# Four graph layers in one launch: leaky relu as a maximum on VectorE, one wide product for maxima and key terms, folded weights and edges first

## The chip, the cores and the metric

One Trainium2 chip, all 8 cores. Each core works on one graph of the batch (1024 nodes, 128 features) and shares nothing with the others. The metric is the device time of the slowest core, in microseconds (us). A core has five engines with instruction streams of their own: PE (TensorE, products into PSUM), DVE (VectorE), ACT (ScalarE), POOL (GpSimd) and SP (SyncE, which only issues transfers here). They wait for one another through semaphores.

## The reference, cut to what matters

```python
h = maximum(layernorm(x), 0); x = x + gnn0(h, adj, ...)   # 3 rounds of A.T @ (h W_l) and a GRU cell
h = maximum(layernorm(x), 0); x = x + gnn1(h, adj, ...)   # 8-head masked attention
h = maximum(layernorm(x), 0); x = x + elu(mask * gat(h, adj, W2, a2))
h = maximum(layernorm(x), 0); x = x + relu(gat(h, adj, W3, a3))

def gat(h, adj, W, a):
    Wh = h @ W
    f1, f2 = Wh @ a[:128], Wh @ a[128:]
    e = leaky_relu(f1[:, None] + f2[None, :], 0.2)
    return softmax(where(adj > 0, e, NEG_BIG), axis=-1) @ Wh
```

In the two graph attention layers (k = 0 and k = 1) a query node i has a term f1[i], a key node j a term f2[j]. The largest score of a query's row is leaky_relu(f1[i] + largest f2 of its neighbours); it is subtracted ahead of the exponential.

## The kernel before, in words

Nodes are cut into 8 tiles of 128 (T = 8) and into two halves of 512. Every instruction of every engine is written out by hand in program order, with semaphore waits; no planner moves anything. PSUM has 8 banks of 128x512 float32.

**Start.** SP issues x in two halves, then the 8 tiles of adj (512 KB each) into 8 staging buffers, then two packs of weights, then the 8 tiles of the transposed adj, each into the staging buffer that the earlier tile has left (`stage_used`). ACT issues one pack of weights. DVE normalises x, step by step for both halves together (`normalise`, L376; its steps are `normalise_steps`, L347: statistics, aggregation, variance, then a wait for POOL's `rstd` of L287, then `xn`). It then writes `hs` (L389) and makes, tile by tile, the matrix `edge01` (L399) and its complement `noedge` (L400). PE folds weight products (L817), transposes `xn` (L810), multiplies the state gates (L837), and sums over neighbours (L848), where each tile of `edge01` takes part in products of a high and a low part of `hs`. PE's state gates wait for the folded weights to be copied out of PSUM (L660), which ACT does behind `h_hi` (L656) and `hT` (L649). The GRU steps begin on DVE at L420, behind all 16 staging instructions. POOL makes `noedge_t` (L296) from the transposed tiles, fills constants (L304), and computes the power of -1/2 (L287) in each norm.

**Attention** (L908 to L977) sits between and is not touched. Its score of a 128x512 block is two products into one bank: an identity times `noedge_t` (L964), then 99 rows of keys and queries (L966).

**Graph attention layers.** For each k: PE transposes the normalised features, forms f2 over all 128 partitions (`f2_of`), f1 (`f1_of`, which ends in four narrow products, `less_rows`, L1046), then the projected states and their columns f1, f2 (L1084). ACT copies out the f1 rows (L749), the columns `fcol` (L740) and the states `wh` (L744). DVE finds the largest f2 of each row's neighbours (L539, 8 tiles), and `maxima` (L542) turns four tiles of them into the row maximum cut into three bfloat16 parts. PE transposes these (L1110), ACT copies them out as 12 rows (L760). Keep-warm products (L803) are placed ahead of the transposition.

The loop then takes 16 steps u (2 halves of queries times 8 key tiles). PE: identity times `noedge_t` (L1103) and four narrow products of 12 rows that subtract the maxima (L1046); DVE: `exponent` (L559), bank + column + relu row; ACT: `relu` (L755) ahead of it and the exponential (L782) behind it; PE: 8 instructions that multiply the probabilities with the states (L1131). Up to u = 7 the scores use two banks and are issued two steps ahead, then four banks and up to four steps ahead. In steps 0, 2 and 3 DVE does one more tile of row maxima, at step 4 the second `maxima`.

Of the kernel before, what the change touches and what calls it, by code (L numbers as in the profile page):

```python
# [7 lines left out]
ACT = mybir.ActivationFunctionType  # L8
ALU = mybir.AluOpType
# [24 lines left out]
RELUS_AHEAD = 4  # L34

# [19 lines left out]
def build(nc, x, adj, adj_t, nodemask, gru_pack, fold_pack, late_pack, out):  # L55
    with ExitStack() as ctx:
# [30 lines left out]
        top_parts = sb("top_parts", [P, 2, PARTS * TH], BF16)  # L87
        top_row = sb("top_row", [PARTS * TH, 2, P], BF16)
# [59 lines left out]
        f1row = qp[:, 0:2, :].rearrange("p a n -> p (a n)").bitcast(F32)  # L148
        gy, gp = work[:, 0:YBUFS, :], work[:, YBUFS:YBUFS + GBUFS, :]
# [16 lines left out]
        def sums(k, half):  # L166
# [9 lines left out]
        CONSTS, FILLS = 4, 6  # L176
# [9 lines left out]
                 "small less_one top_ready top_psum toprow_ready gscore_ready relu_ready arg_ready gprob_ready "  # L186
# [89 lines left out]
        def _(pool):  # L276
# [29 lines left out]

            deviations(0, 1)
# [4 lines left out]
            for h in range(2):  # L312
                pool.wait_ge(S["norm_ready"], 2 * T + (h + 1) * TH)
                x_h = xs[:, h * TH:(h + 1) * TH, :]
                pool.tensor_scalar(x_h, x_h, 1.0, None, ALU.subtract).then_inc(S["less_one"], 1)
            deviations(0, 1)

        @block.vector
        def _(dve):
# [27 lines left out]
            def normalise_steps(h, summed=False):  # L347
# [6 lines left out]
                if not summed:  # L354
                    if not norms[0]:
                        dve.wait_ge(x_in[h], 16)
# [29 lines left out]
            normalise(0, 1)  # L386
            for h in range(2):
# [8 lines left out]
            for t in range(T):  # L396
# [137 lines left out]
            for k in range(2):  # L534
# [7 lines left out]
                def maxima(half):  # L542
# [3 lines left out]
                    part = [top_parts[:, half, p * TH:(p + 1) * TH] for p in range(PARTS)]  # L546
# [12 lines left out]
                def exponent(u):  # L559
# [82 lines left out]
        def _(act):  # L642
# [549 lines left out]
```

## Time and profile before

| | |
|---|---|
| median of 3 runs | 343.33 us (341.49 to 343.99) |
| the profiled execution's own time | 343.73 us |
| its span on the slowest core (core 5) | 341.7 us |
| spans of the other cores | 336.7 to 341.6 us |
| PE busy | 305.4 us, 89% |
| DVE busy | 213.0 us, 62% |
| ACT busy | 153.2 us, 45% |
| POOL busy | 52.3 us, 15% |

The span runs from the first to the last instruction of a core. PE is the engine that is nearly always busy, but a busy PE is not one at its peak: products are pipelined, keep-warm products count as busy, and the granted clock of PE (1.00 is 2.4 GHz, 0.50 is 1.2 GHz) changes over the span. In the first 38 us and at the start of each graph attention layer, PE waits for chains over other engines.

### The profile page before, as it was taken

The numbers are of one execution on the slowest core, as the hardware profiler recorded it, in microseconds if no ns is written. First come the engines' busy times: TensorE is split into PE (matmuls) and PEld (weight loads), VectorE is DVE, ScalarE is ACT, GpSimd is POOL, SyncE is SP. The second block draws the span as 40 slices with busy tenths as digits, with TensorE's granted clock in tenths as the row PEclk, the third lists the DMA queues.
The fourth block names the chain that finished last, engine by engine and source line by source line (L and its number), as shares of the span: only waits on it lengthen the run. The fifth ranks groups of instructions, "written<-read, shape, count | busy, mean of one in ns | idle before, by whom it ended". The sixth has DMA issues, their size and how long they took to land.

```text
span 341.7 us, 4272 instructions; the slowest of 8 cores (336.7 to 341.7 us)
## 1 busy us (share of the span) xinstructions
PE 305.4 (89%) x1537; PEld 141.3 (41%) x1537; DVE 213.0 (62%) x450; ACT 153.2 (45%) x286; POOL 52.3 (15%) x31
## 2 busy tenths in 40 slices
PE   7589899996938589999999899999899999998995
PEld 2234344444512033323332332222464577754674
DVE  0792707257549948835893987432067867759762
ACT  1213526142440006566555555567303858237770
POOL 0208999801110000000000000000013000110000
PEclk9879999996966559999999999999989899999999
DMA  6999100000069800000000000000000000000000
GB/s 168 340 324 344 72 0 0 0 3 0 15 135 121 98 3 0 0 2 1 0 2 1 17 2 0 1 17 15 3 0 0 3 0 2 0 0 2 1 33 31
DMA packets 6116, 15.01 MB, mean 44 GB/s; under 512 B 1472, under 2 KB 1472, under 8 KB 6096
## 3 DMA queue, kind: packets, MB, share of 16 engines
q1 hardware_dynamic: 5856, 13.89, 16.2%
q10 hardware_dynamic: 144, 0.66, 0.9%
q0 software_dynamic: 96, 0.20, 0.2%
q8 instruction: 12, 0.20, 0.2%
q14 instruction: 8, 0.07, 0.1%
HBM read 10.63 MB, written 0.52 MB: 33 GB/s over the span
## 4 chain that ended last, share of the span: by engine, by line
PE 73%; DVE 10%; ACT 6%; issue 5%; DMA 3%; POOL 1%; SPq 1%; DVEq 0%; ACTq 0%
PE banks L1131 10%; PE banks L977 9%; PE banks L964 8%; PE banks L966 8%; PE banks L908 7%; PE banks L848 6%; PE banks L1046 3%; PE banks L803 3%; PE banks L837 3%; DMA xs<-in_x 2%; PE banks L1103 2%; PE banks L1051 2%; PE banks L858 2%; PE banks L860 2%; PE banks L859 2%
## 5 line engine op out<-in xcount | busy, mean ns | idle before, releaser
L712 ACT ACTIVATE work<-banks 128x512 f32<-128x512 f32 x128 | 68.0, 600 | 76.8 <-PE banks L966 76.8
L463 DVE CUSTOM_DVE_ANT_0 junk<-banks,noedge 128x1024 bf16<-128x1024 f32 x64 | 76.9, 1223 | 19.9 <-PE banks L908 17.5
L908 PE MATMUL banks<-k_rows,q_rows 96*128 96x512 bf16 x128 | 43.2, 436 | 9.1 <-DMA k_rows<-kp 5.8
L964 PE MATMUL banks<-noedge_t,identb_s 128*128 128x512 bf16 x128 | 49.1, 383 | 0.4 <-ACT work L712 0.4
L966 PE MATMUL banks<-q_rows,k_rows 99*128 99x512 bf16 x128 | 48.8, 382 | 0.0
L287 POOL TENSOR_TENSOR rstd<-var,minus_half 128x4 f32<-128x4 f32 x8 | 8.1, 1016 | 225.4 <-DVE var L367 225.4
L1131 PE MATMUL banks<-wh,work 128*128 128x129 f32 x256 | 36.0, 290 | 0.1
L977 PE MATMUL banks<-work,vp 128*32 128x512 f32 x256 | 33.8, 605 | 0.0
L1131 PEld LDWEIGHTS banks<-wh,work 128*128 128x128 f32 x256 | 31.4, 197 | 2.7 <-issue 0.6
L565 DVE SCALAR_TENSOR_TENSOR work<-banks,fcol,work 128x512 f32<-128x512 f32 x32 | 23.4, 748 | 10.0 <-PE banks L1046 9.9
L908 PEld LDWEIGHTS banks<-k_rows,q_rows 96*128 96x128 bf16 x128 | 11.4, 104 | 38.5 <-issue 19.2
L782 ACT ACTIVATE work<-work 128x512 f32<-128x512 f32 x32 | 19.9, 621 | 10.9 <-DVE work L565 5.7
L964 PEld LDWEIGHTS banks<-noedge_t,identb_s 128*128 128x128 bf16 x128 | 12.5, 98 | 26.9 <-ACT work L712 12.2
L755 ACT ACTIVATE work<-qp,fcol 128x512 f32<-128x512 f32 x32 | 22.6, 711 | 0.2
L848 PE MATMUL banks<-edge,h_parts 128*128 128x512 f16 x96 | 22.0, 379 | 0.6 <-ACT h_parts L666 0.6
L539 DVE CUSTOM_DVE_ANT_0 junk<-banks,noedge 128x1024 bf16<-128x1024 f32 x16 | 19.0, 1218 | 4.5 <-PE banks L1051 4.5
L803 PE MATMUL banks<-edge 128*128 128x512 f16 x70 | 19.4, 435 | 0.0
L478 DVE RECIPROCAL rl<-banks 128x512 f32<-128x512 f32 x3 | 10.1, 3357 | 13.5 <-PE banks L916 13.5
L966 PEld LDWEIGHTS banks<-q_rows,k_rows 99*128 99x128 bf16 x128 | 12.7, 99 | 12.1 <-issue 0.9
L296 POOL TENSOR_SCALAR noedge_t<-stage 128x1024 bf16<-128x1024 int32 x4 | 14.9, 3714 | 14.2 <-DMA stage<-in_adj_t 13.9
L420 DVE SCALAR_TENSOR_TENSOR work<-banks,gru_s,work 128x512 f32<-128x512 f32 x6 | 4.5, 750 | 18.3 <-ACT work L672 18.3
L837 PE MATMUL banks<-hT,gru_s 128*128 128x512 f32 x24 | 13.0, 675 | 3.3 <-ACT q_rows L660 3.3
(148 smaller groups left out, 355.7 us busy)
## 6 DMA issues: line engine op xcount, KB each, us to landing
stage<-in_adj SPq DMA_DIRECT2D x4, 512.0 KB, 10.2
k_rows<-in_adj SPq DMA_DIRECT2D x4, 512.0 KB, 13.8
stage<-in_adj_t SPq DMA_DIRECT2D x4, 512.0 KB, 10.1
k_rows<-in_adj_t SPq DMA_DIRECT2D x4, 512.0 KB, 10.7
q_rows<-qp SPq DMA_DIRECT2D x6, 192.0 KB, 6.5
k_rows<-kp SPq DMA_DIRECT2D x6, 192.0 KB, 12.4
late_s<-in_late_pack SPq DMA_DIRECT2D x1, 647.0 KB, 14.8
gru_s<-in_gru_pack ACTq DMA_DIRECT2D x1, 643.0 KB, 8.2
```

The source lines that it names most:

```text
L463: v.tensor_tensor_reduce(junk[:, n % 2, :], two_banks(bank), noedge[:, t, :], 1.0, LOWEST, ALU.add, ALU.max, rowmax[:, hp, a * T + t:a * T ...
L565: v.scalar_tensor_tensor(out=y, in0=psum[:, score_bank(u), :], scalar=fcol[:, u % T, 2:3], in1=y, op0=ALU.add, op1=ALU.add).then_inc(S["ar ...
L712: a.activation(work[:, n % PROBS, :], psum[:, 4 + n % 3, :], ACT.Exp).then_inc(S["prob_ready"], 1)
L755: a.activation(gy[:, u % YBUFS, :], f1row[:, halves[u // T]], ACT.Relu, bias=fcol[:, u % T, 1:2]).then_inc(S["relu_ready"], 1)
L803: mm(psum[:, bank, :], source[:, 0:P], source[:, 0:HALF], start=True, stop=True)
L837: mm(psum[:, 4 + 2 * gate + h, :], whh_s[:, gate * D:(gate + 1) * D], hT[:, halves[h]], start=True, stop=False)
L848: last = mm(psum[:, 2 + h, :], m[:, s * P:(s + 1) * P], edge01[:, s, halves[h]], start=(m is h_hi and s == 0), stop=(m is h_lo and s == T ...
L908: last = mm(psum[:, bank + h, :], q_rows[0:ROWS, 2 * hp + a, t * P:(t + 1) * P], k_rows[0:ROWS, 2 * hp + a, halves[h]], start=True, stop=True)
L964: mm(psum[:, 4 + n % 3, :], identb_s[:], noedge_t[:, kt, (j % 2) * HALF:(j % 2 + 1) * HALF], start=True, stop=False)
L966: mm(psum[:, 4 + n % 3, :], k_rows[0:ROWS + PARTS, 2 * hp + j // 2, kt * P:(kt + 1) * P], q_rows[0:ROWS + PARTS, 2 * hp + j // 2, (j % 2) ...
L977: last = mm(psum[SLOT * j:SLOT * (j + 1), 7, :], vp[:, kt, 2 * hp + j // 2, :], work[:, (4 * n + j) % PROBS, :], start=(kt == 0), stop=(kt ...
L1131: last = mm(o[:, i // 2, i % 2, 0:D + 1], gp[:, u % GBUFS, i * P:(i + 1) * P], wh[:, t, 0:D + 1], start=(t == 0 and i % 2 == 0), stop=(t = ...
```

## The change

1. At the start, ACT copies the folded weights first, then `hT`, then `h_hi`. DVE runs the first three norm steps for half 0 and then for half 1, and finishes half 0 (with its `hs`) before half 1. DVE makes all eight tiles of `edge01` and only then all eight of `noedge`, so that the staging buffers are left later.
2. In the graph attention layers ACT's 32 `relu` instructions go. DVE's instruction of step u becomes max(f1 row, column) + bank, the column being -0.8 f2. The key term f2 now has to come through the bank: POOL cuts it into three bfloat16 parts (`cut_keys`, four linked instructions), PE brings the parts of all tiles into rows (`columns_to_rows`, 8 small products), ACT copies them out (2 instructions of 3x512). The maxima come through 4 small products and one copy of 3x512, where it was one transposition and a copy of 12x128.
3. PE's four narrow products of 12 rows a step become one product of 128 rows by 512 columns (maxima, key terms and zero rows). The zeros and ones of its operands are five new fills on POOL.
4. In each layer PE forms the projected states (`states`) ahead of f1, ACT copies all columns ahead of the f1 rows, and PE waits for the parts of the keys ahead of its keep-warm products. Three small scalings of columns take the place of two on ACT, for each k.

```diff
@@ POOL, fills
+            for dst, value in ((left_rows[:], 0.0), (right_rows[:], 0.0), (left_rows[0:PARTS, :], -1.0),
+                               *((right_rows[at:at + PARTS, :, :], 1.0) for at in KEY_AT)):
+                pool.wait_ge(filled_s, filled)
+                pool.memset(dst, value).then_inc(filled_s, 1)
+                filled += 1
+            pool.wait_ge(filled_s, filled)
...
+            def cut_keys(k):
+                part = [key_parts[:, :, p] for p in range(PARTS)]
+                pool.wait_ge(S["fcol_saved"], WH_BANKS * (k + 1))
+                if k:
+                    pool.wait_ge(S["keys_psum"], k)
+                link(pool.tensor_copy(part[0], fcol[:, :, 2]))
+                link(pool.tensor_tensor(key_rest[:], fcol[:, :, 2], part[0], ALU.subtract))
+                link(pool.tensor_copy(part[1], key_rest[:]))
+                pool.tensor_tensor(part[2], key_rest[:], part[1], ALU.subtract).then_inc(S["keyparts_ready"], 1)
+                pool.wait_ge(S["keyparts_ready"], k + 1)
+
+            pool.wait_ge(S["less_one"], 2)
+            cut_keys(0)
             deviations(0, 1)
+            pool.wait_ge(S["rstd_ready"], norms[0])
+            cut_keys(1)
@@ DVE, start
-            normalise(0, 1)
-            for h in range(2):
+            staggered = [normalise_steps(h) for h in range(2)]
+            for steps in staggered:
+                for _ in range(NORM_FIRST):
+                    next(steps)
+            for h, steps in enumerate(staggered):
+                next(steps, None)
                 dve.wait_ge(S["norm_ready"], TH * (h + 1))
                 v.tensor_scalar(hs[:, halves[h]], flat(xn, h), 0.0, H_SCALE, ALU.max, ALU.mult).then_inc(S["hs_ready"], 1)
...
                 v.tensor_scalar(edge01[:, t, :], stage[k], 0.0, None, ALU.not_equal).then_inc(edge_ready, 1)
-                v.tensor_scalar(noedge[:, t, :], stage[k], 0.0, NO_EDGE, ALU.is_le, ALU.mult).then_inc(stage_used[k], 1)
...
+            for t in range(T):
+                v.tensor_scalar(noedge[:, t, :], stage[t], 0.0, NO_EDGE, ALU.is_le, ALU.mult).then_inc(stage_used[t], 1)
@@ DVE, step u
-                    dve.wait_ge(S["relu_ready"], k * STEPS + u + 1)
-                    y = gy[:, u % YBUFS, :]
-                    v.scalar_tensor_tensor(out=y, in0=psum[:, score_bank(u), :], scalar=fcol[:, u % T, 2:3], in1=y,
-                                           op0=ALU.add, op1=ALU.add).then_inc(S["arg_ready"], 1)
+                    v.scalar_tensor_tensor(out=gy[:, u % YBUFS, :], in0=f1row[:, halves[u // T]], scalar=fcol[:, u % T, 1:2],
+                                           in1=psum[:, score_bank(u), :], op0=ALU.max, op1=ALU.add).then_inc(S["arg_ready"], 1)
@@ ACT, start
+            act.wait_ge(wfold_psum, 1)
+            for l in range(LAYERS):
+                a.copy(wfold_s[:, l, :], psum[:, 4 + l, 0:3 * D]).then_inc(wfold_ready, 1)
+            turn_in(0)
             for h in range(2):
                 act.wait_ge(S["hs_ready"], h + 1)
                 a.copy(h_hi[:, halves[h]], hs[:, halves[h]]).then_inc(S["hi_ready"], 1)
-            turn_in(0)
-            act.wait_ge(wfold_psum, 1)
-            for l in range(LAYERS):
-                a.copy(wfold_s[:, l, :], psum[:, 4 + l, 0:3 * D]).then_inc(wfold_ready, 1)
@@ ACT, graph layers
+                def key_rows(h):
+                    act.wait_ge(S["keys_psum"], k + 1)
+                    at = KEY_AT[h]
+                    a.copy(left_rows[at:at + PARTS, halves[h]], psum[at:at + PARTS, bank_a[k][1], :]).then_inc(S["keyrow_ready"], 1)
                 def top_rows(half):
                     act.wait_ge(S["top_psum"], 2 * k + half + 1)
+                    a.copy(right_rows[0:PARTS, half, :], psum[0:PARTS, bank_a[k][1], :]).then_inc(S["toprow_ready"], 1)
+                if k == 0:
+                    turn_in(2, bank_a[0])
+                else:
+                    f1_rows(0)
+                    turn_in(3, bank_a[1], (1,))
+                for b in range(WH_BANKS):
                     columns(b)
+                for h in range(k, 2):
+                    f1_rows(h)
                 for b in range(WH_BANKS):
                     states(b)
+                for h in range(2):
+                    key_rows(h)
                 top_rows(0)
@@ PE, graph layers
+                def columns_to_rows(parts, at):
+                    for i in range(TH):
+                        last = mm(psum[at:at + PARTS, a_banks[1], i * P:(i + 1) * P], parts[:, i, :], identb_s[:], start=True, stop=True)
+                    return last
...
-                    less_rows(b, top_row[:, half, :]).then_inc(S["gscore_ready"], 1)
+                    mm(psum[:, b, :], left_rows[:, t * P:(t + 1) * P], right_rows[:, half, :], start=False, stop=True
+                       ).then_inc(S["gscore_ready"], 1)
...
+                pe.wait_ge(S["keyparts_ready"], k + 1)
+                for h in range(2):
+                    last = columns_to_rows(key_parts[:, h * TH:(h + 1) * TH, :], KEY_AT[h])
+                last.then_inc(S["keys_psum"], 1)
+                pe.wait_ge(S["f1_ready"], 2 * (k + 1))
                 keep_warm(WARM_MAXIMA, score_bank(0))
+                pe.wait_ge(filled_s, ROW_FILLS)
                 top_rows(0)
```

## Rows read from the trace of the kernel before

**Rows 1.** Chain of waits, core 5, start: start us, us, what.
```profile
16.83 1.14 ACT q_rows L660 x3
18.02 5.43 PE banks L837 x8
23.45 6.47 PE banks L848 x30
```
**Rows 2.** Windows, core 5: PE, PEld, DVE, ACT, POOL busy, PEclk, DMA share, GB/s.
```profile
12.00:14.00 2.00, 1.39 (x6) 0.81 (x6) 1.79 (x7) 0.00 (x0) 1.16 (x2) 1.00 1.03 334
...
18.00:20.00 2.00, 1.98 (x3) 0.95 (x4) 2.00 (x4) 0.00 (x0) 0.00 (x0) 0.50 1.01 340
...
22.00:23.00 1.00, 1.00 (x4) 0.47 (x3) 1.00 (x3) 0.00 (x0) 0.00 (x0) 1.00 0.92 281
```
**Rows 3.** Timeline, core 5, start of layer k = 0.
```profile
263.22 2.05 PE L1084 MATMUL banks<-late_s,hT 128*128 128x131 f32 x16
...
265.80 1.14 ACT L744 COPY wh<-banks 128x384 f32<-128x384 f32 x3
...
267.56 0.26 ACT L760 COPY top_row<-banks 12x128 bf16<-12x128 bf16 x1
...
268.62 0.75 DVE L565 SCALAR_TENSOR_TENSOR work<-banks,fcol,work 128x512 f32<-128x512 f32 x1 [0.23 <-PE banks L1046]
```
**Rows 4.** Timeline, weight loads, core 5: one step of the loop, then the next.
```profile
283.82 0.10 PEld L1103 LDWEIGHTS banks<-noedge_t,identb_s 128*128 128x128 bf16 x1
...
284.24 0.22 PEld L1046 LDWEIGHTS banks<-top_row,select_s 12*128 12x128 bf16 x4 [0.32 <-issue]
...
284.56 0.97 PEld L1131 LDWEIGHTS banks<-wh,work 128*128 128x128 f32 x8
```
**Rows 5.** Timeline, core 5, start: start, us, instructions, [idle before <-releaser].
```profile
7.91 0.87 DVE L358 BATCH_NORM_STATS2 stats<-xs 128x6 f32<-128x128 f32 x4 [7.91 <-DMA xs<-in_x]
...
8.95 2.20 PE L817 MATMUL banks<-gru_s 128*128 128x384 f32 x6 [1.39 <-DMA gru_s<-in_gru_pack]
...
9.55 0.87 DVE L358 BATCH_NORM_STATS2 stats<-xs 128x6 f32<-128x128 f32 x4 [0.76 <-DMA xs<-in_x]
...
12.21 2.13 DVE L373 TENSOR_SCALAR xn<-xs,mv,rstd 128x128 f32<-128x128 f32 x8 [1.04 <-POOL rstd L287]
...
15.76 1.08 ACT L649 ACTIVATE hT<-banks 128x512 f32<-128x512 f32 x2
...
25.55 0.69 DVE L400 TENSOR_SCALAR noedge<-k_rows 128x1024 bf16<-128x1024 int32 x1
...
32.86 0.75 DVE L420 SCALAR_TENSOR_TENSOR work<-banks,gru_s,work 128x512 f32<-128x512 f32 x1 [6.61 <-ACT work L672]
```
**Rows 6.** Timeline, POOL: a small fill, a long fill, two powers.
```profile
1.19 0.10 POOL L290 MEMSET minus_half<- 128x8 f32 x1
...
59.60 6.92 POOL L304 MEMSET k_rows<- 32x8192 bf16 x1
...
254.64 2.02 POOL L287 TENSOR_TENSOR rstd<-var,minus_half 128x4 f32<-128x4 f32 x2 [159.18 <-DVE var L367]
```
**Rows 7.** The late adj tiles in their buffers: issue times, and time to landing.
```profile
L245 SPq DMA_DIRECT2D k_rows<-in_adj x4: 759/792/1217, 5.0 to 7.5; - x4
...
DMA to landing us min/median/max: 10.3/12.0/14.8
```
**Rows 8.** Timeline, core 5, start of layer k = 1.
```profile
305.66 0.59 ACT L749 COPY qp<-banks 128x512 f32<-128x512 f32 x1 [1.92 <-PE banks L1046]
...
310.48 0.22 PE L1110 MATMUL banks<-identb_s,top_parts 128*12 128x128 bf16 x1 [0.92 <-DVE top_parts L557]
```
**Rows 9.** Timeline, PE, core 5: scores of the attention between.
```profile
225.17 0.38 PE L964 MATMUL banks<-noedge_t,identb_s 128*128 128x512 bf16 x1
225.39 0.38 PE L966 MATMUL banks<-q_rows,k_rows 99*128 99x512 bf16 x1
225.70 1.07 PE L977 MATMUL banks<-work,vp 128*32 128x512 f32 x8
```

More of the change, by code:

```diff
@@ L33 @@
 STEPS = 2 * T
-RELUS_AHEAD = 4
 TOP_AT = 5
@@ L86, in build @@
         alone_row = sb("alone_row", [TH, 2, P], BF16)
-        top_parts = sb("top_parts", [P, 2, PARTS * TH], BF16)
-        top_row = sb("top_row", [PARTS * TH, 2, P], BF16)
+        top_parts = sb("top_parts", [P, 2, TH, PARTS], BF16)
+        key_parts = sb("key_parts", [P, T, PARTS], BF16)
+        key_rest = sb("key_rest", [P, T])
+        left_rows = sb("left_rows", [P, N], BF16)
+        right_rows = sb("right_rows", [P, 2, HALF], BF16)
         mask_s = sb("mask_s", [P, T])
@@ L185, in build @@
                  "wh_psum wh_ready f2_ready f1_psum f1_ready fcol_saved alone_ready alone_psum alone_saved "
-                 "small less_one top_ready top_psum toprow_ready gscore_ready relu_ready arg_ready gprob_ready "
+                 "small less_one top_ready top_psum toprow_ready key_link keyparts_ready keys_psum keyrow_ready gscore_ready arg_ready gprob_ready "
                  "gpv_step gout_ready elu_out result_ready mask_in divided ctx_in rcp_ready spread_ready last_divided wo_ready gfold_ready").split()
@@ L354, in normalise_steps @@
                 if not summed:
-                    if not norms[0]:
+                    if norms[0] < 2:
                         dve.wait_ge(x_in[h], 16)
@@ L545, in maxima @@
                     c = slice(half * TH, (half + 1) * TH)
-                    part = [top_parts[:, half, p * TH:(p + 1) * TH] for p in range(PARTS)]
+                    part = [top_parts[:, half, :, p] for p in range(PARTS)]
                     dve.wait_ge(S["rowmax_done"], k * T + (half + 1) * TH)
@@ L683, in _ @@
                 a.copy(warep_s[:, k, 1, :], psum[:, 6 + k, P:2 * P]).then_inc(S["gfold_ready"], 1)
-                a.activation(gw_s[:, k, D:D + 2], psum[:, 6 + k, 2 * P:2 * P + 2], ACT.Copy, scale=1.0 - SLOPE
-                             ).then_inc(S["gfold_ready"], 1)
-                a.activation(gw_s[:, k, D + 2:D + 3], psum[:, 6 + k, 2 * P + 1:2 * P + 2], ACT.Copy, scale=SLOPE
-                             ).then_inc(S["gfold_ready"], 1)
+                for c, of, scale in ((0, 0, 1.0 - SLOPE), (1, 1, SLOPE - 1.0), (2, 1, 1.0)):
+                    a.activation(gw_s[:, k, D + c:D + c + 1], psum[:, 6 + k, 2 * P + of:2 * P + of + 1], ACT.Copy, scale=scale
+                                 ).then_inc(S["gfold_ready"], 1)
             turn_in(1)
@@ L727, in _ @@
             for k in range(2):
-                turn_in(2 + k, bank_a[k], (0, 1) if k == 0 else (1,))
                 def projected(b):
@@ L784, in _ @@
                         top_rows(1)
-                    if u + RELUS_AHEAD < STEPS:
-                        relu(u + RELUS_AHEAD)
                     if k == 0 and u == T + 5:
@@ L1062, in f1_of, with states @@
                     less_rows(f1_bank[h], alone_row[:, h, :]).then_inc(S["f1_psum"], 1)
+                def states():
+                    for t in range(T):
+                        b = wh_banks[k][t // PER_BANK]
+                        last = mm(psum[:, b, t % PER_BANK * WEXT:(t % PER_BANK + 1) * WEXT], hT[:, t * P:(t + 1) * P],
+                                  gw_s[:, k, :], start=True, stop=True)
+                        if t % PER_BANK == PER_BANK - 1 or t == T - 1:
+                            last.then_inc(S["wh_psum"], 1)
                 if k == 0:
@@ L1067, in _ @@
                         f2_of(h)
+                    states()
                     for h in range(2):
@@ L1078, in _ @@
                     f2_of(1)
+                    states()
                     f1_of(1)
-                for t in range(T):
-                    b = wh_banks[k][t // PER_BANK]
-                    last = mm(psum[:, b, t % PER_BANK * WEXT:(t % PER_BANK + 1) * WEXT], hT[:, t * P:(t + 1) * P],
-                              gw_s[:, k, :], start=True, stop=True)
-                    if t % PER_BANK == PER_BANK - 1 or t == T - 1:
-                        last.then_inc(S["wh_psum"], 1)
-                pe.wait_ge(S["f1_ready"], 2 * (k + 1))
+                def columns_to_rows(parts, at):
+                    for i in range(TH):
+                        last = mm(psum[at:at + PARTS, a_banks[1], i * P:(i + 1) * P], parts[:, i, :], identb_s[:], start=True, stop=True)
+                    return last
                 def gat_scores(u):
```

41 lines of the change are left out of this document (17 added, 24 removed).

## The prediction

> **What bounds it now.** I read the windows of the span first, then the chain of waits, then the timeline of the start and of the two graph attention layers. The chain runs through PE almost everywhere, so what the change moves on other engines counts only where PE waits for them. That is so in three places.
> At the start PE's state gates wait until 18.02 for the folded weights, the last thing that ACT copies there; then come 5.43 us for 8 gate products [rows 1], many of them at the slow clock: the granted clock is 1.00 at 12 to 14, 0.50 (1.2 GHz) at 18 to 20 and 1.00 again at 22 [rows 2].
> At the entry of each graph layer PE waits for the first maxima, until the first exponent at 268.62 in k = 0 [rows 3].
> In the loops PE is full from step 5 on: a step takes 1.63 us, of which the states' 8 products take 0.88 [rows 4]. Up to step 5 DVE is the bound: its exponents, three tiles of row maxima and the second `maxima` stand end to end.
>
> **The start.** Half 0 of x lands at 7.91 and half 1 at 9.55, but `xn` waits for both and begins at 12.21, 0.27 us a tile [rows 5]. Staggered, DVE has finished half 1's three steps at about 9.55 + 0.87 + 0.63 = 11.05; half 0's power, 1.01 us (half of 2.02) [rows 6], is back before that. So `xn` of half 0 ends at 12.15, and that of half 1, behind an `hs` of 0.38, at 13.65. PE's fold ends at 11.15 [rows 5]; its three copies, 1.14 us, end at 12.45. `hT`, 0.54 each [rows 5], follows at 13.1 for half 0 and 14.6 for half 1. The gates start at 13.15 instead of 18.02. At the full clock a float32 product of 512 columns takes 0.43, eight end at 16.55, and the low part of `hs` is ready by then. Edges come every 0.6 us, PE takes 4 x 0.216 = 0.86 per tile (30 products in 6.47) [rows 1], so DVE does not bound. The last tile of adj lands at 7.5 + 14.8 = 22.3 [rows 7]; PE wants it 6.0 us after it starts summing, at 22.6 or later.
> The clock decides the rest. It now falls just before 15, after a gap and a few transpositions, and is back at 21.5, 3.5 us after PE resumed. PE will resume before that fall, which need not prevent it. I take the fall at 14.9 and the return 3.5 us on, as quick as it now is after PE resumes: half of 3.5 is lost, 1.7. The sum over neighbours then starts at 18.25 instead of 23.45: **-5.2**.
> Bounds: low as long as now (6.6 us, 3.3 lost) gives -3.6. No fall gives -6.9; but DVE's first GRU step, wanted at 32.86 - 6.9 = 25.95 [rows 5], would stand behind the complements, which end not at 26.2 but at 22.3 + 0.7 + 8 x 0.6 = 27.8. ACT's next copies wait for that step, and I let most of the delay count: -5.5. In my own case DVE is wanted at 27.65 and free at 27.8, so the complements just hide.
> What else moves: the staging buffers come free 5 to 7 us later, and SP's 8 transfers of the transposed adj wait for them; but the two weight packs keep the transfers busy until about 25.6, so POOL's first tile comes at 27.1 to 27.5 instead of 27.07. POOL's five new fills, 1024 elements each, cost 0.85 each by the fill of 8192 in 6.92 [rows 6]: POOL is done at 71 instead of 66.7 and is wanted at 79. Nothing. ACT's extra scalings run beside PE's keep-warm products. Nothing. Attention moves earlier as a whole, since none of its transfers hangs on absolute time.
>
> **The entries.** k = 0: the 16 projections (2.05) [rows 3] go ahead of f1, so the second f1 row copy ends at 265.8, about 1.9 later. On ACT the states (1.14) [rows 3], two key copies and one maxima copy stand behind it. A copy of 12x128 takes 0.26 [rows 3] and one of 128x512 takes 0.59 [rows 8]; I price by width, 0.52 to 0.58 for 3x512. The keys end at 267.9 and the maxima at 268.8, where their copy now ends at 267.82. On PE the keep-warm products (9 x 0.216) wait for the f1 rows and end at 267.8, so both engines allow the same time. The identity product is already done, one wide product with its 0.4 of latency follows, and the first exponent is at 269.2: **+0.6**. k = 1: the transposition at 310.48 waits for DVE's maxima [rows 8], and the keep-warm ends at 310.15, before it. Four small products and the wider copy make **+0.2**.
> `cut_keys` on POOL: its columns are saved at 262.65 (k = 0) and 306.5 (k = 1), and PE wants the parts at 265.2 and 307.95. Slack: 2.5 and 1.45. No row shows its operations. From below, a fill of 8 elements is 0.10; from above, a power on 4 elements is 1.01 [rows 6], 2.0 on 8 if its price is per element. A cast or subtraction is nearer to the fill, having no power in it; with 0.2 for each hand-over I take 0.35 x 4 = 1.4: nothing. At 1.2 each it costs 2.3 + 3.4 = 5.7, since PE's keep-warm and the maxima stand behind that wait.
>
> **The loops.** From the identity's load to the narrow ones is 0.42, from those to the states' 0.32 [rows 4]: 0.11 ahead of the identity and 0.1 at each of the two changes. In the attention the wide second product follows after 0.22, and the float32 ones after 0.31 [rows 9]. So a step becomes 0.11 + 0.22 + 0.31 + 0.88 = 1.52: -0.11 in each of steps 7 to 11, and -0.5 at step 6, where three pairs are issued in a row. Step 5's probabilities come 0.3 earlier, as ACT has no `relu` in the way. In all -1.4 a layer. Steps 0 to 4 stay bound by DVE, whose instruction keeps its form (one bank, one row, one column); its new wait on the exponential eight steps back was ACT's before and is long met. ACT's 32 `relu` were beside PE's work: nothing. Layers: 0.6 + 0.2 - 2 x 1.4 = **-2.0**.
> The Trainium skill, TensorE: Matmul & The Clock Gate (Back-to-back issue gap), puts a warm product at N/2.4 ns plus 2.5: four of 128 columns take 223 ns, one of 512 takes 216. By that alone the wide product would save 0.2 us over all 32 steps. The narrow group occupies 320 ns here [rows 4], which is why the sum does not go by it.
>
> **Sum.** -5.2 - 2.0 = -7.2: the profiled 343.7 becomes 336.5. The median of the runs is 0.4 lower, so **336.1**.
>
> **Rivals.**
> The clock at the start stays low as long as now: 343.3 - 3.6 - 2.0 = 337.7. For it: the gap after the fold remains. Chance 0.13.
> It never falls: 343.3 - 5.5 - 2.0 = 335.8. For it: less idle time ahead of 14.9. Chance 0.10.
> An identity product is followed by its gap whatever comes next here: a step stays at 1.63 and only the 0.3 at step 5 is left, in all 343.3 - 5.2 + 0.8 - 0.6 = 338.3. Rows 9 speak against it. Chance 0.08. The page's rule would come out near the same time.
> The start gives nothing, because the sum over neighbours waits for tiles of adj: 341.3. The landing times [rows 7] speak against it. Chance 0.05.
> **Slower: POOL's cut.** If each instruction costs as a power does per element, 2.0 + 0.2, a cut takes 8.8: 6.3 + 7.35 on the path, 349.8. It decides from (2.5 + 1.45 + 7.2) / 8 = 1.4 us an instruction on. Chance 0.05, and 0.05 for 1.2 each (341.8).
>
> **Numbers.** The forecast has 0.54, with a range of its own of 334 to 338.5: 0.5 for each entry, 0.7 for the loops, 1 for how the clock falls on the slowest core. 333 to 341 takes in all but the slow cuts. A change of about 1%, 3.4 us, is what measurement can tell from none: faster is below 339.9. The forecast and the first three rivals hold 0.85, of which I give 0.83 to faster; same 0.11, slower 0.06.
>
> **What would show it.** Right: gates starting near 13.2 and the sum over neighbours near 18; loop steps of 1.52; the time from `hT` to the first exponent of k = 0 longer by 0.6. Wrong: PE idle ahead of the key products, which is POOL too slow; edges later than PE's products; DVE's first GRU step held by the complements for over 1 us; a clock of 0.50 beyond 19.

## The result: faster by 2.7%, and the profile after

The changed kernel takes 334.55 us (median of 4 runs, 332.52 to 335.18) beside 343.66 us of the kernel before in the same comparison (341.49 to 344.90): ratio 0.9731, 95% interval 0.9665 to 0.9797. The forecast was 336.1 with a range of 333 to 341. Some executions run in a slower state, in which the cores of one die show a lower clock; all times and ratios here are of the other executions. The profiled execution took 335.18 us; its span is 332.9 us on the slowest core, core 2, the others 326.3 to 329.6. Busy time by engine (us, share of the span, instructions), then the granted clock by slice:

```profile
PE 296.5 (89%) x1451; PEld 137.8 (41%) x1469; DVE 214.1 (64%) x450; ACT 139.3 (42%) x260; POOL 59.0 (18%) x44
...
PEclk9999899995967559999999999999979999999999
```

Since cores differ by up to 6.6 us, I compare the mean over 8 cores of the moment at which a marked instruction starts (for "end", finishes):

| moment, mean of 8 cores, us | before | after | moved by |
|---|---|---|---|
| first gate product | 17.3 | 13.3 | -4.1 |
| first product of the sum over neighbours | 22.6 | 16.7 | -5.9 |
| states of layer 1 cut into parts (ACT, `h_hi`) | 40.0 | 35.0 | -5.0 |
| the attention's output projection starts | 247.0 | 242.3 | -4.8 |
| first exponent, k = 0 | 266.1 | 262.1 | -4.0 |
| end of the last states' products, k = 0 | 292.2 | 285.1 | -7.0 |
| first exponent, k = 1 | 308.2 | 301.8 | -6.4 |
| end of the last states' products, k = 1 | 334.5 | 324.9 | -9.6 |

So the start gives 5.0, the two entries cost 0.75 and 0.7 (0.68 before rounding), and the two loops give 3.0 and 3.2 on the mean core.

**The start.** Windows of core 2 (columns as in Rows 2):

```profile
12.00:14.00 2.00, 1.61 (x7) 0.92 (x7) 1.93 (x8) 0.91 (x3) 0.13 (x1) 1.00 0.96 307
14.00:16.00 2.00, 2.00 (x6) 0.87 (x5) 1.86 (x6) 1.56 (x3) 0.00 (x0) 1.00 0.98 350
...
18.00:20.00 2.00, 2.00 (x11) 0.90 (x10) 1.47 (x3) 0.00 (x0) 0.00 (x0) 1.00 0.94 303
...
32.00:36.00 4.00, 4.00 (x10) 1.77 (x9) 1.44 (x2) 1.22 (x2) 3.92 (x2) 0.60 0.93 286
```

The clock is 1.00 where it was 0.50 [rows 2]; on this core it falls later, at 32 to 36. The timeline of ACT and then of PE shows the new order: the folded weights' copies first, `hT` in halves behind them, the gates at 13.74:

```profile
11.01 1.24 ACT L698 COPY q_rows<-banks 128x384 f32<-128x384 f32 x3 [8.55 <-PE banks L852]
12.45 0.60 ACT L691 ACTIVATE hT<-banks 128x512 f32<-128x512 f32 x1 [0.20 <-PE banks L845]
...
13.74 0.60 PE L872 MATMUL banks<-hT,gru_s 128*128 128x512 f32 x1
```

In the chain of waits of the same core (start, us, what) the last tile of adj lands at 22.26, its edges take 0.69, and then the complements stand on the path until the first GRU step on DVE at 28.12:

```profile
6.92 15.34 DMA k_rows<-in_adj
22.28 0.69 DVE edge L438
22.97 3.67 DVE noedge L446 x7
...
28.12 0.76 DVE work L460
...
32.10 1.71 PE banks L894 x2
33.81 1.63 PE banks L895 x2
```

Products that take 0.86 a pair in the next GRU layer of this core take 1.63 and 1.71 a pair here, at the lower clock.

**The loops.** PE's weight loads in the steady part of k = 0, core 2:

```profile
278.57 0.10 PEld L1144 LDWEIGHTS banks<-noedge_t,identb_s 128*128 128x128 bf16 x1
278.68 0.10 PEld L1148 LDWEIGHTS banks<-right_rows,left_rows 128*128 128x128 bf16 x1
278.90 1.08 PEld L1180 LDWEIGHTS banks<-wh,work 128*128 128x128 f32 x8
279.89 0.10 PEld L1144 LDWEIGHTS banks<-noedge_t,identb_s 128*128 128x128 bf16 x1
```

From identity to identity is 1.32 us, where it was 1.63. The load of the identity is followed by that of the wide product after 0.11 instead of 0.42, and no load waits [rows 4].

**The entries.** ACT and PE before the first exponent of k = 0, core 2:

```profile
262.20 1.14 ACT L783 COPY wh<-banks 128x384 f32<-128x384 f32 x3
263.36 1.18 ACT L794 CAST left_rows<-banks 3x512 bf16<-3x512 f32 x2
264.82 0.57 ACT L798 CAST right_rows<-banks 3x512 bf16<-3x512 f32 x1 [0.28 <-PE banks L1130]
...
262.35 2.12 PE L838 MATMUL banks<-edge 128*128 128x512 f16 x9 [0.35 <-ACT qp L787]
264.40 0.39 PE L1130 MATMUL banks<-identb_s,top_parts 128*3 128x128 bf16 x4
265.54 0.38 PE L1148 MATMUL banks<-right_rows,left_rows 128*128 128x512 bf16 x1 [0.76 <-ACT right_rows L798]
```

Keep-warm products (L838) and ACT's queue end at the same time, as forecast. The maxima's copy of 3 rows by 512 takes 0.57 (12 by 128 took 0.26, rows 3).

### The profile page after: what moved, and what is told of

The parts are those of the page before. It is cut to its first block, busy times and chain, and to the rows that moved or that the text cites. A ratio compares the mean times of both kernels' runs of the same rounds, so it can differ in the third digit from the quotient of the medians.

```text
span 332.9 us, 4098 instructions; the slowest of 8 cores (326.3 to 332.9 us)
## 1 busy us (share of the span) xinstructions
PE 296.5 (89%) x1451; PEld 137.8 (41%) x1469; DVE 214.1 (64%) x450; ACT 139.3 (42%) x260; POOL 59.0 (18%) x44
## 4 chain that ended last, share of the span: by engine, by line
PE 68%; DVE 12%; issue 6%; DMA 5%; ACT 5%; SPq 2%; POOL 0%; DVEq 0%; ACTq 0%
PE banks L1012 9%; PE banks L1180 8%; PE banks L1001 8%; PE banks L999 7%; PE banks L943 7%; DMA k_rows<-in_adj 5%; PE banks L883 4%; PE banks L838 4%; PE banks L1086 2%; PE banks L1148 2%; DVE junk L579 2%; PE banks L894 2%; PE banks L893 2%; PE banks L895 2%; SPq L249 1%
## 5 line engine op out<-in xcount | busy, mean ns | idle before, releaser
L999 PE MATMUL banks<-noedge_t,identb_s 128*128 128x512 bf16 x116 | 44.2, 381 | 0.4 <-ACT work L753 0.4
L1180 PE MATMUL banks<-wh,work 128*128 128x129 f32 x256 | 33.2, 278 | 0.4
L607 DVE SCALAR_TENSOR_TENSOR work<-qp,fcol,banks 128x512 f32<-128x512 f32 x32 | 23.1, 743 | 6.2 <-PE banks L1148 5.8
L838 PE MATMUL banks<-edge 128*128 128x512 f16 x70 | 19.3, 434 | 0.4 <-ACT qp L787 0.3
L300 POOL TENSOR_SCALAR noedge_t<-stage 128x1024 bf16<-128x1024 int32 x4 | 15.0, 3757 | 16.9 <-DMA stage<-in_adj_t 16.7
L883 PEld LDWEIGHTS banks<-edge,h_parts 128*128 128x128 f16 x96 | 9.1, 98 | 15.5 <-issue 3.6
L300 POOL TENSOR_SCALAR noedge_t<-k_rows 128x1024 bf16<-128x1024 int32 x4 | 14.9, 3714 | 0.3
L1148 PE MATMUL banks<-right_rows,left_rows 128*128 128x512 bf16 x32 | 12.1, 379 | 2.1 <-ACT right_rows L798 1.5
```

What stands on the lines that cost most here:

```text
L300: pool.tensor_scalar(noedge_t[:, t, :], stage[k], 0.0, NO_EDGE, ALU.is_le, ALU.mult).then_inc(stage_used[k], 1)
L607: v.scalar_tensor_tensor(out=gy[:, u % YBUFS, :], in0=f1row[:, halves[u // T]], scalar=fcol[:, u % T, 1:2], in1=psum[:, score_bank(u), :], ...
L838: mm(psum[:, bank, :], source[:, 0:P], source[:, 0:HALF], start=True, stop=True)
L883: last = mm(psum[:, 2 + h, :], m[:, s * P:(s + 1) * P], edge01[:, s, halves[h]], start=(m is h_hi and s == 0), stop=(m is h_lo and s == T ...
L999: mm(psum[:, 4 + n % 3, :], identb_s[:], noedge_t[:, kt, (j % 2) * HALF:(j % 2 + 1) * HALF], start=True, stop=False)
L1180: last = mm(o[:, i // 2, i % 2, 0:D + 1], gp[:, u % GBUFS, i * P:(i + 1) * P], wh[:, t, 0:D + 1], start=(t == 0 and i % 2 == 0), stop=(t = ...
```

## The experiments

The diffs shown are against the changed kernel. In the list of each expectation "theory 1" is mine at that time.

**1. The start alone.** All of the graph layers' part is undone (relu on ACT, four narrow products, no key terms).

> The kernel before with the change's start alone: norm steps half by half, folded weights copied first, all edges ahead of all complements. The graph layers are as before. My account after the result: the start alone is worth 4.5 to 5 us in the mean of the cores (5.9 earlier at the sum over neighbours, of which about 1 is lost to complements in front of DVE's first GRU step and about 0.5 to DVE's longer products of two tiles beside POOL): 343.7 - 4.7 = 339.0, ratio 0.986. Granted clock 1.00 from 11 to 26 on most cores. Rival A (start and layers help one another, the layers need the shifted start): ratio above 0.99. Rival B (nearly all of the gain is the start): ratio below 0.98.

Measured: 339.24 us (338.55 to 339.77, three executions), ratio 0.9872 (0.9835 to 0.9909). The sum over neighbours starts 5.7 earlier on the mean core and the end comes 5.2 earlier. The clock is 1.00 from 12 to 36 us on all cores. From the sum over neighbours to layer 1's states it takes 17.3 to 18.7 us, where it was 17.3 on every core before.

**2. The layers alone.**

```
-            staggered = [normalise_steps(h) for h in range(2)]
...
+            normalise(0, 1)
...
+                v.tensor_scalar(noedge[:, t, :], stage[k], 0.0, NO_EDGE, ...)   # beside each edge
...
+            turn_in(0)          # ahead of the folded weights' copies
```

> The changed kernel with its start put back as before: norm of both halves together, folded weights copied last, complement beside each edge. My account: loops 2.6 shorter each, entry of k = 0 later by 0.7 and of k = 1 by 0.6: -3.9 in all, 343.7 - 3.9 = 339.8, ratio 0.989; loop steps of 1.32, from the first exponent to the last product of states 23.1 us. Rival A (layers and start depend on each other): ratio above 0.995. Rival B (the layers alone are the larger part): ratio below 0.98. My prediction had -2.0 for the layers, ratio 0.994.

Measured: 338.10 us, ratio 0.9836 (0.9805 to 0.9867). The sum over neighbours starts at 22.9 (22.6 before), k = 0's entry is 19.6 to 20.3 us from the attention's output projection to the first exponent (18.9 to 19.4 before), from the last products of k = 0 to the first exponent of k = 1 it is 16.6 to 16.7 (16.0), and both loops are 23.1 on all cores. 0.9872 x 0.9836 is 0.9710, which is 0.9731 within the intervals: no sign that either part needs the other.

**3. Four narrow products again, with all 128 rows.** Is it their number or their shape that made the gap?

```
-                    mm(psum[:, b, :], left_rows[:, t * P:(t + 1) * P], right_rows[:, half, :], start=False, stop=True ...)
+                    for i in range(TH):
+                        last = mm(psum[:, b, i * P:(i + 1) * P], left_rows[:, t * P:(t + 1) * P],
+                                  right_rows[:, half, i * P:(i + 1) * P], start=False, stop=True, ...)
```

> The changed kernel with the wide product of a step cut into four products of 128 columns, all with the same 128 rows. Theory 1: the step became 1.32 because each product now has 128 rows, so that no time is lost at the change from the identity to it and from it to the states; four products of 128 columns then cost 4 x 0.056 instead of 0.216, steps of 1.32 to 1.35, loop 23.1 to 23.6 us. Theory 2: the number of products (four loads of weights in place of one) was the cost: steps of 1.5 to 1.63, loop 25 to 25.7 us.

Measured: 334.09 us in one run, loops of 23.5 on all cores. The weight loads of core 2:

```profile
278.25 0.10 PEld L1144 LDWEIGHTS banks<-noedge_t,identb_s 128*128 128x128 bf16 x1
278.36 0.42 PEld L1149 LDWEIGHTS banks<-right_rows,left_rows 128*128 128x128 bf16 x4
278.74 0.97 PEld L1182 LDWEIGHTS banks<-wh,work 128*128 128x128 f32 x8
```

Again 0.11 behind the identity. Most of the loops' gain (2.2 of 2.6 us) has nothing to do with one product instead of four.

**4. The wide product with fewer rows.** The same product reads rows 0 to 66 (`left_rows[0:67]`), which hold all terms, or rows 0 to 2 alone, which leaves the key terms out of the scores.

> The changed kernel with the wide product over 67 rows instead of 128; the 61 rows left out are zero. Theory 1 (full rows make the changes between products free): steps go back towards 1.5, loop about 25 us. Theory 2 (one wide product makes them free, whatever its rows): steps stay at 1.32, loop 23.1 us. With the one ahead, this tells rows from width.

> The changed kernel with the wide product of a step over rows 0 to 2 alone, one product of 3x128 and 3x512; the key terms are left out. Four narrow products of 128 rows gave loops of 23.5 us, one wide product of 67 rows 23.1. Theory 1 (what cost time before was a weight load that covers few rows, 12 then, 3 here): an idle gap of 0.1 comes back on both sides of the product, steps of 1.52, loop above 24.5 us. Theory 2 (the gaps belonged to four products that are both short and of few rows): one wide product of 3 rows stays at 1.32, loop 23.1 us.

Measured with 67 rows: 334.20 us (one run), loops of 23.1, no gap. With 3 rows: the profiled execution took 340.13 us, the loops 25.8 on eleven and 27.3 on five of the 16. Core 1, weight loads:

```profile
281.21 0.10 PEld L1144 LDWEIGHTS banks<-noedge_t,identb_s 128*128 128x128 bf16 x1
281.62 0.09 PEld L1148 LDWEIGHTS banks<-right_rows,left_rows 3*128 3x128 bf16 x1 [0.32 <-issue]
281.94 0.97 PEld L1180 LDWEIGHTS banks<-wh,work 128*128 128x128 f32 x8 [0.23 <-issue]
282.83 0.10 PEld L1144 LDWEIGHTS banks<-noedge_t,identb_s 128*128 128x128 bf16 x1
```

This is the old step (1.62 us here, 1.63 before) with a single wide product and no `relu` on ACT. So the loops' gain is the row count of the weights between two full-row products: 3 and 12 rows have the gaps, 67 and 128 have none. Where between 12 and 67 it turns was not tried. The removed `relu` gave nothing that can be seen.

**5. The folded weights' copies last on ACT,** with all else of the changed start kept.

```
-            act.wait_ge(wfold_psum, 1)
-            for l in range(LAYERS):
-                a.copy(wfold_s[:, l, :], psum[:, 4 + l, 0:3 * D]).then_inc(wfold_ready, 1)
             turn_in(0)
...
+            act.wait_ge(wfold_psum, 1)
+            for l in range(LAYERS):
+                a.copy(wfold_s[:, l, :], psum[:, 4 + l, 0:3 * D]).then_inc(wfold_ready, 1)
```

> The changed kernel with ACT's copies of the folded weights put back behind hT and the high part of hs; norm and edges stay as changed. Theory 1 (the clock stays at 1.00 because PE resumes by 13 to 14): PE's gates start at about 16.5, the granted clock falls to 0.50 near 14 and the sum over neighbours starts near 21 to 22. Theory 2 (the clock stays up whatever ACT does first, as the transpositions now come in two groups): gates start at 16.5, clock 1.00, sum over neighbours at about 20.

Measured: 338.36 us (one run). The gates start at 16.6 in the mean, 3.4 later than in the changed kernel and 0.7 earlier than before the change, and the sum over neighbours starts 0.2 earlier than before (22.4). Windows of core 1:

```profile
14.00:16.00 2.00, 0.02 (x1) 0.00 (x0) 1.97 (x7) 1.87 (x5) 0.00 (x0) 1.00 1.09 373
16.00:18.00 2.00, 1.08 (x2) 0.56 (x3) 2.00 (x4) 0.87 (x3) 0.00 (x0) 0.56 0.94 303
18.00:20.00 2.00, 2.00 (x4) 0.94 (x3) 1.22 (x3) 0.00 (x0) 0.00 (x0) 0.50 1.03 361
...
22.00:24.00 2.00, 2.00 (x6) 0.71 (x5) 1.98 (x4) 0.00 (x0) 0.00 (x0) 0.73 0.61 245
```

PE idles at 14 to 16, and then the clock is 0.50 (1.2 GHz) until 23 on this core and until 20 to 22.5 on the others. Without the order of ACT's copies nearly the whole gain of the start is gone; the staggered norm and edges ahead of complements give 0.2 alone. Whether the order alone would give the gain, with both halves normalised together, was not tried.

**6. No reading of SBUF by POOL beside the GRU steps.** POOL fills `noedge_t` with zero instead of computing it, and DVE's complements are multiplied by 0, so the masks are left out.

> The changed kernel with POOL's eight noedge_t tiles filled with zero instead of computed from the staging buffers, and with DVE's complements multiplied by zero: the mask of the attention and graph attention layers is left out, every instruction of DVE keeps its size. POOL then reads no SBUF during the GRU layers. Theory 1 (DVE's products of two SBUF tiles are held up by POOL's tiles): products of 1.27 and 1.41 us in the GRU layers go, all are 0.69, and from the first h_hi of layer 1 to the folds it takes 40.1 to 40.3 us on every core instead of up to 40.8. Theory 2 (no contention, the longer ones are chance or clock): still up to 40.8 to 40.9 on half of the cores.

Measured: 334.17 us (one run). First core 5 of the changed kernel, DVE and POOL; then the same DVE instruction on core 4 of this one:

```profile
35.03 1.27 DVE L468 TENSOR_TENSOR work<-work 128x512 f32<-128x512 f32 x1 [0.55 <-ACT work L720]
...
26.30 15.76 POOL L300 TENSOR_SCALAR noedge_t<-stage 128x1024 bf16<-128x1024 int32 x4 [15.08 <-DMA stage<-in_adj_t]
```

```profile
36.35 0.69 DVE L467 TENSOR_TENSOR work<-work 128x512 f32<-128x512 f32 x1 [0.55 <-ACT work L719]
```

The products of two operands in SBUF, at 723 to 811 ns in the mean of each line on core 2 after the change, are all at 691 and 692 here, and from layer 1's states to the folds it takes 39.7 to 40.2 us (40.1 to 40.9). The stretching is real and worth up to about 0.7 us; it was there before too (40.1 to 40.8). It goes with what POOL does, not with POOL being busy: on the 8 cores of the changed kernel 22 of the 96 products beside POOL's tiles are longer than 0.72, and none of the 48 others; here 39 of 144 lie beside a fill of POOL (0.95), which writes SBUF and reads nothing, and none is.

**7. Three complements placed between the last edges.** Between the last edges DVE waits for tiles of adj; the three complements go there.

```
+                if t == 5:
+                    complement(0)
+                if t == 6:
+                    complement(1)
+                    complement(2)
...
-            for t in range(T):
+            for t in range(3, T):
```

> The changed kernel with three complements moved into DVE's waits for the last tiles of adj: edges 0 to 5, complement 0, edge 6, complements 1 and 2, edge 7, complements 3 to 7. Theory 1 (complements in front of DVE's first GRU step cost 1 to 1.5 us, and more where PE's wait then lets the clock fall at about 30): from the sum over neighbours to layer 1's h_hi it takes 17.3 us as before the change, instead of 17.5 to 20.0; mean of the cores 1.0 to 1.5 us shorter, 334.5 - 1.3 = 333.2, ratio to the kernel before 0.969. Theory 2 (something else bounds the first GRU layer, such as POOL or the clock's phase): no difference, ratio 0.973.

Measured: 333.25 us (332.82 to 333.39), ratio 0.9700 (0.9636 to 0.9764). From the sum over neighbours to layer 1's states it is 17.3 us on seven cores and 17.5 on one, as theory 1 had it. But three cores lost clock before that. Windows of core 3:

```profile
13.00:15.00 2.00, 1.83 (x5) 1.00 (x6) 1.93 (x9) 0.99 (x3) 0.00 (x0) 0.75 0.96 311
15.00:18.00 3.00, 3.00 (x6) 1.26 (x5) 2.77 (x6) 1.05 (x3) 0.00 (x0) 0.60 0.97 339
```

and their sum over neighbours starts at 18.4 to 19.2. This order changes nothing before 15 us, so the fall isn't its doing.

**8. Each complement right behind its edges,** that is, "edges ahead of complements" undone.

> Undoes one part of the change: each complement of a tile of edges is taken right behind its edges instead of behind all of them; the weights' copies stay as changed. Theory 1: DVE then takes 1.2 us a tile where PE wants one in 0.86, but the tiles come from HBM before PE gets to them only for the first, so the sum over neighbours is later by 1 to 2.5 us than in the changed kernel (16.7 us on the mean core), and the first GRU step no longer waits for the complements (17.3 us from the sum over neighbours to layer 1's states): the total within 1 us of the changed kernel's 334.6. Rival: the PE loses clock in the gaps between the tiles, and the start is 4 us or more later, near that of the kernel before.

Measured: 335.32 us (one run). The sum over neighbours starts at 17.5 on the mean core, 0.8 later and not 1 to 2.5; but from there to layer 1's states it takes 18.8 to 18.9 on six cores, and there the missing time stands: DVE gives a tile each 1.2 us, and PE runs out of edges at its end. The GRU step then waits for no complement:

```profile
27.26 0.75 DVE L459 SCALAR_TENSOR_TENSOR work<-banks,gru_s,work 128x512 f32<-128x512 f32 x1 [3.07 <-ACT work L713]
```

Within 1 us of the changed kernel, as expected. From the sum to layer 1's states it takes 18.5 on the mean core, 18.3 after the change: what one order loses at the first GRU step the other loses in the sum. Layer 1's states come at 36.0 here and at 35.0 after the change, at up to 35.8 in the other experiments with edges first; one execution doesn't tell so small a difference from none.

**9. ACT's copies of the states behind the maxima, four keep-warm products instead of nine.**

```
-WARM_START, ..., WARM_MAXIMA = 21, 14, 8, 20, 10, 9
+WARM_START, ..., WARM_MAXIMA = 21, 14, 8, 20, 10, 4
...
-                for b in range(WH_BANKS):
-                    states(b)
...
+                for b in range(WH_BANKS):
+                    states(b)
```

> At the entry of each graph layer, ACT's copies of the states are queued behind the copy of the first maxima instead of ahead of the f1 row copies, and the keep-warm products ahead of the maxima are four instead of nine. The order of the work elsewhere is that of the changed kernel (334.6 us). Theory 1: what bounds the entry is ACT's queue and the keep-warm products. From the last softmax's transposition to the first exponent takes 18.7 instead of 19.7 us in k = 0; in k = 1, where the transposition waits for DVE's maxima, at most 0.6 less than 16.65; together 1.0 to 1.6 us, 333.2 us. Rival: DVE's first maxima bound the entry already, so the time stays at 334.6 and the PE is only idle for longer ahead of the maxima. Second rival: with fewer products beside the wait the granted clock falls in the first loop steps, which costs 1.5 us or more in a loop: 336 us.

Measured: 333.39 us (333.13 to 335.23), ratio 0.9719 (0.9675 to 0.9763). The entry of k = 0 takes 18.7 us on four cores, 18.9 on one and 19.2 on three (19.6 to 20.1 after the change), that of k = 1 is unchanged at 16.6 to 16.7; the loops stay at 23.1 to 23.2. ACT on core 1, then windows of the same core from 0.5 us behind the first exponent of k = 1:

```profile
257.63 0.57 ACT L798 CAST right_rows<-banks 3x512 bf16<-3x512 f32 x1 [0.39 <-PE banks L1130]
258.12 1.10 ACT L783 COPY wh<-banks 128x384 f32<-128x384 f32 x3
```

```profile
299.00:301.00 2.00, 1.79 (x7) 1.11 (x7) 2.00 (x5) 0.63 (x1) 0.00 (x0) 0.50 0.00 0
301.00:303.00 2.00, 2.00 (x14) 1.79 (x13) 2.00 (x5) 1.26 (x2) 0.00 (x0) 0.76 0.00 0
```

The fall that the second rival feared did come: on five of the eight cores the clock is 0.50 for the first 3 us of the loop of k = 1. PE stands idle for 1.45 us ahead of the products of the maxima there, 0.38 in the changed kernel. But it cost at most 0.1 us, and not 1.5.

Theory 1 holds for k = 0; in k = 1, where DVE's maxima come last, nothing is to be had. The stretch of k = 0 is 0.9 us shorter on the mean core; the medians, 333.39 and 334.55, differ by more, but the executions of the two overlap.

**10. Experiments 7 and 9 together.**

> The states' copies behind the maxima as in the kernel before this one in the list, and three of the complements of the edges placed into the gaps of DVE's start, as in the earlier experiment that took 333.25 us. If the two act in different stretches they add: 333.25 - 1.3 = 332.0 us by theory 1 of the entry, 333.2 by its first rival. In the start the time from the sum over neighbours to layer 1's states is 17.3 us on all cores.

Measured: 332.47 us (331.85 to 333.72), ratio 0.9688 (0.9639 to 0.9737): the fastest kernel of this study by its median. 332.0 was expected if both act in full. k = 0's entry is 18.7 on six cores; layer 1's states come after 17.3 to 17.7; the clock was 0.50 for a part of 14 to 18 on three cores, and at the start of the loop of k = 1 on five. The spans averaged over all cores and four executions of each are 328.8 us for the changed kernel, 327.9 for experiment 7, 328.7 for 9 and 328.1 for 10. By that the gain of 7 is there, that of 9 in its own stretch isn't seen in the whole, and 10 is not ahead of 7: that the two add up is not shown.

## Why the prediction was right, and where it was not

The time was in the range and the part-by-part sum had the right sign everywhere: -8.5 between the two profiled executions against -7.2. Two steps at the start failed, with errors that nearly cancel. The loops and the entry of k = 1 were mis-sized: on the mean core the layers' part is -4.8, where -2.0 was forecast. The time is in the range because the range reached 3 us below the forecast, not because the layers were understood.

- **Gates at 13.15:** mean 13.3, core 2 at 13.74. Right, and by the mechanism named (experiment 5). The last tile of adj lands at 22.26 (22.3 forecast), so the rival in which tiles of adj take the gain away fell too.
- **"I take the fall at 14.9", cost 1.7:** this step failed. In the changed kernel the granted clock is 1.00 on all eight cores from 12 to 24 us, and the sum over neighbours starts at 16.7 and not at 18.25. Over the ten executions with the new order of ACT (the changed kernel and all experiments but 2 and 5) the clock fell between 12 and 18 on 14 of 80 cores and was back by 20; with the old order (the kernel before, experiments 2 and 5) it fell on 24 of 24. Which cores it hits differs from one execution to the next, and what decides it is left open.
- **"So the complements just hide":** failed, as a consequence. On all eight cores the stretch to layer 1's states grew, to 17.5 to 20.0 us from 17.3. This is what the rival "it never falls" had worked out, with -5.5; the mean core moved -5.0. The two misses nearly cancel, and so -5.2 for the start looks better than it was. What that rival did not see either is core 2: PE is idle from 28.7 to 30.9, while DVE finishes its complements and then takes its GRU step; its clock averages 0.60 over 32 to 36, and it loses the time that it had kept before. The stretch is longer by more than 1 us on three cores, one of the signs of being wrong that the prediction names. A fall between 28 and 36 is seen on 10 of 56 cores where all complements stand in front of the GRU step (seven executions of those ten), and on none of 24 where some or all are placed earlier (experiments 7, 8 and 10).
- **POOL:** the four operations of `cut_keys` take 0.20 to 0.21 each and 1.05 us in all with their hand-overs (1.4 assumed). The slower rival needed 1.4 for each. The timeline of core 5:

```profile
256.07 0.20 POOL L341 CAST key_parts<-fcol 128x8 bf16<-128x8 f32 x1 [2.75 <-ACT fcol L779]
...
256.91 0.21 POOL L344 TENSOR_TENSOR key_parts<-key_rest,key_parts 128x8 bf16<-128x8 f32 x1
```

- **Entry of k = 0, +0.6:** +0.75. Right; experiment 9 takes it back by shortening the two engines that were named.
- **Entry of k = 1, +0.2:** +0.7, too small. About 0.3 is the way from DVE's last step of the maxima to the exponent: 0.14 to the transposition, 0.40 for its products, 0.58 for the copy and 0.39 for the wide product, as the chain of waits of core 2 has it:

```profile
304.14 0.40 PE banks L1130 x4
...
304.56 0.58 ACT right_rows L798
...
305.28 0.39 PE banks L1148
...
305.69 0.75 DVE work L607
```

  The other 0.35 comes out of the loop's own gain. Before the change `xn` of the next norm ends at 295.61 and PE's last product at 295.82, and the reciprocal that this product releases starts at once (core 5):

```profile
294.50 1.11 DVE L373 TENSOR_SCALAR xn<-xs,mv,rstd 128x128 f32<-128x128 f32 x4 [1.16 <-POOL rstd L287]
295.85 0.18 DVE L575 RECIPROCAL rinv<-banks 128x4 f32<-128x4 f32 x1 [0.25 <-PE banks L1131]
```

  Now PE is done at 289.03, while DVE is still at `xn`, and the reciprocal starts 0.38 behind (core 2):

```profile
288.38 1.11 DVE L408 TENSOR_SCALAR xn<-xs,mv,rstd 128x128 f32<-128x128 f32 x4 [1.22 <-POOL rstd L291]
289.41 0.18 DVE L617 RECIPROCAL rinv<-banks 128x4 f32<-128x4 f32 x1
```

  In experiment 4 with 3 rows, where the loop has its old length, the same stretch is 16.3, only 0.3 over the old one. The prediction asked of no step what is late next when the loop ends earlier.
- **The loops, -1.4 a layer:** mis-sized; measured -2.6 (25.7 to 23.1) between loops at the full clock. The failed terms of the step are the 0.11 ahead of the identity product, which the sum kept, and the 0.31 from the wide product to the states, taken from the attention's float32 products [rows 9]. Starts of PE's products on core 2:

```profile
278.68 0.38 PE L1144 MATMUL banks<-noedge_t,identb_s 128*128 128x512 bf16 x1
278.90 0.38 PE L1148 MATMUL banks<-right_rows,left_rows 128*128 128x512 bf16 x1
279.11 1.05 PE L1180 MATMUL banks<-wh,work 128*128 128x129 f32 x8
```

  The next identity starts at 280.00. That is 0.22 + 0.21 + 0.89 = 1.32, where 0.11 + 0.22 + 0.31 + 0.88 = 1.52 was forecast. Why the attention's step is 0.31 is open: its float32 products have weights of 32 columns, and its load there waits for ACT by the profile. Between loops of the same clock the later steps 6 to 11 give 5 x 0.31 = 1.55, the three pairs in a row 0.63 and the first five steps 0.4, where 0.55, 0.5 and 0.3 stood. The 0.3 had the wrong reason too: with 3 rows, where `relu` is gone and the gaps are not, step 5 starts no earlier than before. And "Steps 0 to 4 stay bound by DVE" was read from a loop with a fall of the clock (core 5, k = 0, steps of 2.46 and 2.33): in the 11 loops at the full clock the three steps behind the first already took PE's 1.63, and they take 1.42, 1.33 and 1.51 now.
- **Falls of the clock in the loops,** which the prediction left out: 5 of 16 loops of the kernel before took 27.2 us with one, 5 of 16 did with 3 rows (27.3), 7 of 16 in experiment 1 (one of them 28.7). The clock falls 1.6 to 2.5 us into such a loop. With nine keep-warm products ahead of the maxima and no gaps, none of 128 loops has a fall; with four (experiments 9 and 10) 10 of 32 have one, all in k = 1 and at 0.7 us or earlier, and none takes more than 23.4. So the costly falls come with the gaps; how is not shown. They raise the loops' gain to 3.0 and 3.2 on the mean core.
- **The rival that the gap follows an identity product whatever comes next** (338.3) fell. Rows 9, which spoke against it, have a second product of 99 rows and no gap; by experiments 3 and 4 it is these rows that count, not that it is one wide product.
- **The rule of the Trainium skill.** By TensorE: Matmul & The Clock Gate (Back-to-back issue gap) of the Trainium skill four narrow products against one wide one cost 0.1 us a layer. With full rows they cost 0.4 a layer here (23.5 against 23.1), four times that; the gap that the change removed is another thing.

## What to carry to other kernels

In a pipelined loop on TensorE look at the distance between weight loads, and treat a stationary operand of a few rows as dear even where its product is short: padding it with zeros to full rows took 0.31 us off each step here. When a copy is all that the next long stretch of products waits for, put it first in its queue; the work that is put off must still be done somewhere, so look for the gaps it fits into ahead of the next consumer. And for a gain in one stage, ask which engine sets its end once this one is faster, and price that too.

## What the runs showed of the hardware

- Weights of 3 or 12 rows between products with 128-row weights: the load itself takes 0.09 to 0.10 us like any other, but it starts 0.42 behind the load before instead of 0.11, and the next load starts 0.32 behind it instead of 0.22. With 67 or 128 rows neither is seen. The Trainium skill, TensorE: Matmul & The Clock Gate (LDWEIGHTS (loading the stationary operand)), has the load's time depend on the columns alone. The duration of the loads agrees; the step of the loop, 1.63 against 1.32 with the same 128 columns, does not go by it.
- A DVE product of two operands in SBUF takes 0.69 us, and up to 1.56 (experiment 10; 1.45 after the change) while POOL reads SBUF in instructions of 3.6 to 4.4 us; others in the same stretch keep their 0.69, and so do all beside POOL's fills (experiment 6). The Trainium skill, SBUF — State Buffer (SBUF: two separate sides), calls the ports that these engines share an exclusive lock for the whole instruction. That the two collide is borne out by experiment 6; a wait of a whole instruction of POOL is not, since the longest excess is 0.87 us: that product starts 0.02 us behind an instruction of POOL of 3.6 and ends 2 us before it does.
- ACT's copies out of PSUM went by the width and not by the rows: 3 by 512 takes 0.57, 128 by 512 takes 0.59, 12 by 128 takes 0.26.
- The clock's fall at the start came on all cores with the old order and on 14 of 80 with the new, in other places each time, so a comparison by the slowest core alone mixes it with the effect of an edit.
